# Attention kernel: rounds of narrow matmuls grouped in pairs and one triple instead of standing singly

**Profiler page.** The page is one execution under the profiler, slowest core; times in us unless marked ns, Lnnn a source line. Parts: engine busy times, 40 slices in busy tenths (PEclk is TensorE's granted clock), DMA queues, the critical chain, the costliest instruction groups (busy, mean ns, idle before and its releaser), DMA issues. The chain is left out here.

```text
span 6610.9 us, 110105 instructions
## 1 busy us (share of the span) xinstructions
PE 5919.1 (90%) x30544; PEld 2208.9 (33%) x30544; DVE 4756.4 (72%) x6624; ACT 3535.9 (53%) x4150; POOL 4823.2 (73%) x2345
## 2 busy tenths in 40 slices
PE   8999998787899999878799999987879999998786
PEld 2222222455322222245432222224543222222454
DVE  6777773787777777378777777737877777773786
ACT  4555555454465656545446555554544555555453
POOL 2888885688288888568828888846982888884788
PEclk8999999898899999989889999998988999999898
DMA  0000000000000000000000000000000000000000
GB/s 29 0 0 0 0 0 0 1 0 0 26 0 0 0 0 0 0 1 0 1 26 0 0 0 0 0 0 1 0 6 20 0 0 0 0 0 0 1 0 13
DMA packets 7117, 21.81 MB, mean 3 GB/s; under 512 B 2592, under 2 KB 2720, under 8 KB 6816
## 3 DMA queue, kind: packets, MB, share of 16 engines
q1 hardware_dynamic: 6944, 19.62, 0.8%
HBM read 10.96 MB, written 8.39 MB: 3 GB/s over the span
## 5 line engine op out<-in xcount | busy, mean ns | idle before, releaser
L1018 DVE TENSOR_REDUCE arena<-ps 128x1 f32<-128x512 f32 x4096 | 2656.6, 688 | 821.7 <-PE ps L397 793.7
L803 ACT ACTIVATE arena<-ps 128x1024 f32<-128x1024 f32 x2048 | 2044.2, 1024 | 1275.2 <-PE ps L407 1269.1
L1247 POOL TENSOR_TENSOR arena<-arena 128x1024 f32<-128x1024 f32 x640 | 1505.8, 2353 | 563.4 <-PE ps L425 354.8
L1251 POOL TENSOR_TENSOR arena<-arena 128x1024 f32<-128x1024 f32 x640 | 1508.9, 2358 | 98.5 <-ACT arena L803 57.7
L397 PE MATMUL ps<-arena 96*128 (+1 forms) x4096 | 1492.9, 396 | 31.9 <-DVE arena L1018 27.1
L422 PE MATMUL ps<-arena 128*32 128x512 f32 x8192 | 1490.9, 606 | 21.3 <-POOL arena L1251 20.5
L425 PE MATMUL ps<-arena,cst 128*32 128x512 f32 x2816 | 1473.2, 606 | 0.0
L407 PE MATMUL ps<-arena 98*128 (+1 forms) x4096 | 1218.5, 384 | 124.5 <-ACT arena L803 124.5
L1282 POOL TENSOR_TENSOR arena<-arena 128x1024 f32<-128x1024 f32 x448 | 847.6, 1913 | 201.7 <-DVE ps L1141 195.9
L397 PEld LDWEIGHTS ps<-arena 96*128 (+1 forms) x4096 | 396.2, 97 | 1550.3 <-DVE arena L1018 989.5
L898 ACT ACTIVATE ps<-ps 128x1024 f32<-128x1024 f32 x448 | 431.4, 1007 | 673.4 <-PE ps L605 673.1
(11 more groups left out here) (113 smaller groups left out, 5169.6 us busy)
## 6 DMA issues: line engine op xcount, KB each, us to landing
x<-x_in SPq DMA_DIRECT2D x16, 512.0 KB, 7.5
out<-arena SPq DMA_DIRECT2D x16, 512.0 KB, 7.1
arena<-arena SPq DMA_DIRECT2D x256, 1.0 KB
cst<-consts_in SPq DMA_DIRECT2D x1, 2320.5 KB, 9.0
arena<-raw_in SPq DMA_DIRECT2D x1, 192.0 KB, 9.0
```

Of the source, the lines that this page charges most:

```text
L803: nc.scalar.activation(p32[:, u % NB, :], src, ACT.Exp, scale=SCALE).then_inc(s_p32, 1)
L1018: nc.vector.tensor_reduce(mx[:, m:m + 1], ps[:, bank, :], AX.X, ALU.max).then_inc(s_red, 1)
L1247: nc.gpsimd.tensor_tensor(acc[:, g % 2, :], p32[:, u % NB, :], p32[:, (u + 1) % NB, :], ALU.add).then_inc(s_pair, 1)
L1251: nc.gpsimd.tensor_tensor(acc[:, g % 2, :], acc[:, g % 2, :], p32[:, (u + 2) % NB, :], ALU.add).then_inc(s_acc, 1)
```

**Starting point.**

| engine | busy us | share of the span |
|---|---|---|
| TensorE matmul | 5919.1 | 90% |
| VectorE | 4756.4 | 72% |
| GpSimd | 4823.2 | 73% |
| ScalarE | 3535.9 | 53% |

**Task.**

```python
n = h * w                                   # 4096 pixels, HEADS = 4, HD = 32
scores = jnp.einsum('bhdn,bhdm->bhnm', q, k) * scale
attn = jax.nn.softmax(scores, axis=-1)
out = jnp.einsum('bhnm,bhdm->bhdn', attn, v)
out = jnp.einsum('bchw,oc->bohw', out.reshape(b, c, h, w), proj_w) + proj_b[None, :, None, None]
x = x + out
```

**Patch.** Before, rounds stand one to a step, in the middle of the step's maxima (the last three in step 15, with a maximum ahead of each). Afterwards every step issues all its maxima first; rounds come in pairs at the end of steps 4, 7, 10 and 13, and the last three (8, 9, 10) at the end of step 0 of the next tile. The number of maxima per step changes, the turn moves from step 1 to step 2, and ScalarE reads the output bank of the last tile after steps 4, 6 and 8 instead of 1, 4 and 6. The loops of TensorE take step 0 of the next tile into the body of this one. The work itself is the same.

```diff
@@ -48,32 +48,27 @@
 TILES = 4 * NCH
 GROUPS_J = 6
 ROUNDS = 11
-READ_SUMS = (1, 4, 6)
+READ_SUMS = (4, 6, 8)
 EPS = 1e-5
 QS = 16.0
 SCALE = 1.0 / (QS * QS * float(np.sqrt(HD)))
 ROW = 256.0
 
 
-def step_order(u):
-
-    counts = {"R": (3, 2, 2), "first": (1, 1, 1), "last": (3, 2, 0, 3)}
-    n = counts["first"][u] if u < 3 else counts["last"][u - 12] if u >= 12 else counts["R"][u % 3]
-    lo = sum(len([m for m in step_order(v) if not isinstance(m, str)]) for v in range(u))
-    maxima = list(range(lo, lo + n))
-    if u == UNITS - 1:
-        return [maxima[0], "R8", maxima[1], "R9", maxima[2], "R10"]
-    if u < 3 or u % 3 == 2:
-        return maxima
-    before = 2 if n == 3 else 1
-    return maxima[:before] + [f"R{2 * (u // 3 - 1) + u % 3}"] + maxima[before:]
+MAXIMA = (2, 2, 1, 2, 3, 2, 2, 3, 1, 2, 3, 1, 2, 3, 2, 1)
+ROUNDS_AT = {4: (0, 1), 7: (2, 3), 10: (4, 5), 13: (6, 7), UNITS: (8, 9, 10)}
+
+
+def maxima_of(u):
+
+    lo = sum(MAXIMA[:u])
+    return list(range(lo, lo + MAXIMA[u]))
 
 
 def ring_order():
 
-    behind = {1: ["turn", "none"], 8: ["spread"], 11: ["project"]}
-    return [what for u in range(UNITS) for what in
-            [m for m in step_order(u) if not isinstance(m, str)] + behind.get(u, [])]
+    behind = {2: ["turn", "none"], 8: ["spread"], 11: ["project"]}
+    return [what for u in range(UNITS) for what in maxima_of(u) + behind.get(u, [])]
 
 
 RING = ring_order()
@@ -328,13 +323,14 @@
 
         def heads(eng, body):
 
-            body(0, 0, True, True, True)
+            body(0, 0, (True, True, True), (False, True, True))
             for h in range(HEADS):
-                lo, hi = max(h * NCH, 1), min((h + 1) * NCH, NJ - 2)
+                lo, hi = max(h * NCH, 1), min((h + 1) * NCH, NJ - 3)
                 with eng.Fori(0, hi - lo) as t:
-                    body(t + lo, h, False, True, True)
-            body(NJ - 2, HEADS - 1, False, True, False)
-            body(NJ - 1, HEADS - 1, False, False, False)
+                    body(t + lo, h, (False, True, True), (False, True, True))
+            body(NJ - 3, HEADS - 1, (False, True, True), (False, True, False))
+            body(NJ - 2, HEADS - 1, (False, True, False), (False, False, False))
+            body(NJ - 1, HEADS - 1, (False, False, False), None)
 
 
         @block.tensor
@@ -458,25 +454,38 @@
                 for u in range(LAG):
                     scores(0, u, 0)
 
-                def attend(j, h, first, has_next, has_max):
+                def step(j, u, flags, rounds=()):
+
+                    first, has_next, has_max = flags
                     J = b * NJ + j
                     real = ring_real(first, has_next, has_max)
-                    for u in range(UNITS):
-                        if u + LAG < UNITS:
-                            scores(j, u + LAG, head_base(j))
-                        elif has_next:
-                            scores(j + 1, u + LAG - UNITS, head_base(j + 1))
-                        for what in step_order(u):
-                            if isinstance(what, str):
-                                pv_round(j, h, int(what[1:]))
-                            elif has_max:
-                                max_tile(j + 2, what, head_base(j + 2), *in_ring(b, j, what, real))
-                        if u == 1 and has_next:
-                            turn_max(J + 1, *in_ring(b, j, "turn", real))
-                        if u == 8 and not first:
-                            spread_sums(J - 1, *in_ring(b, j, "spread", real))
-                        if u == 11 and not first:
-                            out_project(J - 1, *in_ring(b, j, "project", real))
+                    if u + LAG < UNITS:
+                        scores(j, u + LAG, head_base(j))
+                    elif has_next:
+                        scores(j + 1, u + LAG - UNITS, head_base(j + 1))
+                    for m in maxima_of(u):
+                        if has_max:
+                            max_tile(j + 2, m, head_base(j + 2), *in_ring(b, j, m, real))
+                    for r in rounds:
+                        pv_round(*r)
+                    if u == 2 and has_next:
+                        turn_max(J + 1, *in_ring(b, j, "turn", real))
+                    if u == 8 and not first:
+                        spread_sums(J - 1, *in_ring(b, j, "spread", real))
+                    if u == 11 and not first:
+                        out_project(J - 1, *in_ring(b, j, "project", real))
+
+                def attend(j, h, flags, behind):
+
+                    for u in range(1, UNITS):
+                        step(j, u, flags, [(j, h, r) for r in ROUNDS_AT.get(u, ())])
+                    behind_it = [(j, h, r) for r in ROUNDS_AT[UNITS]]
+                    if behind is None:
+                        for r in behind_it:
+                            pv_round(*r)
+                    else:
+                        step(j + 1, 0, behind, behind_it)
+                step(0, 0, (True, True, True))
                 heads(pe, attend)
                 tail = b * RING_IMAGE + RING_FIRST + NJ * len(RING)
                 spread_sums(b * NJ + NJ - 1, RB3[0], tail + 1)
@@ -1071,10 +1080,10 @@
                         chunk_max(J + 1, RING_START + b * RING_IMAGE + RING_FIRST + j * len(RING))
                         dve.wait_ge(s_cneg, J + 2)
                     for u in range(UNITS):
-                        for m in step_order(u):
-                            if has_max and not isinstance(m, str):
+                        for m in maxima_of(u):
+                            if has_max:
                                 reduce_tile(j + 2, m, bank(m))
-                        if u == 1 and has_next:
+                        if u == 2 and has_next:
                             max_rows(J + 1, bank("turn"))
                         if u == 8 and not first:
                             scale_sums(J - 1, bank("spread"))
```

**Predicted.** TensorE's order set the time before; grouped, it was expected to wait for VectorE through three PSUM banks. Losses of 0.6, twice 0.1 and little change gave about 0.8 us a tile, about 100 us over 128 tiles: 6715 us, range 6625 to 6800.

**Outcome.** Change in run time: +2.3%.

The changed kernel takes 6771.76 us (median of four runs, 6760.06 to 6774.57), the kernel before 6617.33 us beside it; the ratio is 1.0233 (95% interval 1.0219 to 1.0246). It is slower by 154 us. The execution that was profiled took 6760.06 us, its span is 6758.3 us.

What follows compares the result with a forecast made beforehand.

Steps and rivals of the forecast that it cites:

- The cause that it named: In attention, during a pair of about 1.85 us no maximum is made; VectorE has at most three tiles stored, then restarts late.
- The stretch with seven maxima and a pair: Three attention steps with seven maxima and two joined rounds: 5.7 us against 5.1 before, 0.6 us lost.
- A reduction was put at 0.64 us: VectorE's time per maxima tile in attention, from seven reductions in 4.49 us; three of them delay the fourth's start to 2.78.
- the stretches with the spread and the projection matmul: Two further stretches of each attention tile, said to lose perhaps 0.1 us each.
- Around the tile's end: End of each attention tile, where TensorE already waits over 1 us: little change expected.
- The saving of the grouping: Joined rounds on TensorE: six times 0.18, or 1.1 us a tile, saved if TensorE stays the bound.
- The other outcome that it weighed: VectorE's idle time in attention absorbs the bursts, TensorE stays the bound: 1.1 us x 128 tiles off, 6475 us; faster 0.18.

**Why the prediction was right, and where its size was off.**

The prediction was slower, by about 100 us; slower by 154 us was measured. The cause that it named is the main cause of the outcome: while two rounds follow one another (1.85 us) no maximum is made, VectorE works off its three tiles and runs dry, and afterwards TensorE has to wait, because a fourth maximum needs a bank that VectorE has not yet freed. Two experiments show it. With VectorE's reductions halved in both kernels (256 of the 512 columns) the grouping is faster by 114 us instead of slower by 154; and with three of the four pairs taken apart again, and nothing else changed, the kernel falls from 6771.76 to 6585.87 us.

- The stretch with seven maxima and a pair was worked out at 5.7 us against 5.1 before: restart of VectorE, three reductions, the last maximum, the pair. It measured 5.66 against 5.11. This step held. A reduction was put at 0.64 us there, from seven in 4.49 us, but the last of those had to wait for its matmul (begun at 634.56, and a result is taken up about 0.43 us after that); without a break they follow one another every 0.60 us.
- For the stretches with the spread and the projection matmul the prediction allowed a loss of 0.1 us each. They lost 0.16 and 0.22, though each has one maximum less than before (six instead of seven, 0.22 us each); for the same work that is about 0.38 and 0.44, an estimate. VectorE is idle for 1.30 to 1.38 us behind the pair there as well. These terms were guessed instead of worked out, and the moved maxima were not counted.
- Around the tile's end the prediction said "little change", as TensorE waits there over 1 us anyway. From round 6 to round 0 of the next tile the time went from 12.65 to 12.96 us. By stretches this is the term that was mis-sized most, 0.31 us a tile or 40 of the 54 us that were missing. But the two maxima that left the stretches before stand here now (13 instead of 11, at least 0.44 us); without them, by that estimate, the tile's end would have gained about 0.13 us. TensorE waited for an exponential here before, and hardly does so now (the kernel before, then the changed one):

```profile
624.91 0.60 PE L407 MATMUL ps<-arena 98*128 x2 [0.95 <-ACT arena L803]
```

```profile
639.92 0.60 PE L403 MATMUL ps<-arena 98*128 x2 [0.20 <-ACT arena L812]
```

  In its place come waits for VectorE, of which the kernel before had one of 0.17 us; behind the triple of the changed kernel:

```profile
645.89 0.60 PE L403 MATMUL ps<-arena 98*128 x2
646.80 0.39 PE L393 MATMUL ps<-arena 96*128 x1 [0.31 <-DVE arena L1027]
647.36 0.39 PE L393 MATMUL ps<-arena 96*128 x1 [0.17 <-DVEq L1046]
...
648.82 0.39 PE L393 MATMUL ps<-arena 96*128 x1 [0.18 <-DVE arena L1027]
```

  Eight maxima and the turn of the row maxima stand here in a row with no round between them, and TensorE waits for VectorE in each of the three rows with a bracket. With halved reductions the same stretch takes 12.27 us in the changed kernel and 12.62 in the one before; so the halving takes 0.69 us off here where it had taken 0.03. With the triple's rounds one to a step again, 0.20 us a tile came back in this stretch (23 us in the kernel), and the three waits stayed. What the new numbers of maxima, the moved turn and the later reading of the sums each do by themselves, no run shows.
- The saving of the grouping was put at 1.1 us a tile if TensorE stayed the bound. With halved reductions the grouped tile is 0.95 us shorter. That is near, but it is not joined rounds alone: TensorE's shorter wait for an exponential is in it too. In the kernel as it is the waits for VectorE hide the saving: halving the reductions takes 2.49 us a tile off the changed kernel and only 0.30 off the one before.
- The other outcome that it weighed, that VectorE's idle time (a quarter of the stretch) would absorb the bursts, didn't happen. That idle time lies behind the pairs, where there is nothing to reduce, and TensorE could not run ahead into it: from 300 to 900 us its matmuls for the maxima waited for VectorE 119 times, against 20 before. No run changed the number of banks, so what a longer ring would give is open.

With 0.55, 0.16, 0.22 and 0.31 in place of 0.6, 0.1, 0.1 and nothing, the sum is 1.24 us a tile. That the forecast came within 54 us rests on the one stretch that was worked out; the other three terms were all too small.

**What to carry to other kernels.**

Grouping like matmuls saves the switches between them, but it also makes bursts, and a short ring between two engines lets the producer run ahead only by as many results as it has banks. Work out one period by hand: how long the consumer lives on a full ring (here three reductions, about 2 us), how long the producer does something else (1.85 us of rounds, then 0.44 of scores, then a matmul and its way to the consumer), and how many results the producer may make before it needs a freed bank. A consumer that is 70% busy, as VectorE is here, can still set the time. A cheap test is to make the consumer's work smaller in both kernels: if the order of the two turns round, the consumer's pace behind the ring is the cause. And when two schedules are compared stretch by stretch, count the work in each stretch first: here one maximum more or less was worth about as much as the difference.

**What the runs showed of the hardware.**

A round of four narrow matmuls, 32 columns wide, costs more when it stands alone. Alone it took 1.00 us up to the next matmul in the kernel before (632.90 to 633.90), and it started 0.31 us after a maximum that itself needs 0.22; in the changed kernel a second round behind the first adds only 0.85 us (1.85 for two). So one change of the kind of matmul, there and back, costs about 0.2 us. The Trainium skill, TensorEngine Tiling (Array Packing), section Tiling Modes, says that changing the tiling mode, and not just the tile, drains TensorE. The trace agrees in so far as each such change costs time; it does not show whether a drain is what makes up the 0.2 us.

Reductions on VectorE follow one another closer than their records are long: seven took 4.28 us without a break in the changed kernel, so (4.28 - 0.69) / 6 = 0.60 us from one to the next, where one record is 0.68 to 0.69 us. Halving the columns from 512 to 256 took 0.27 us off a record of 0.69; by an estimate from these two sizes, about 0.15 us of a record doesn't depend on the columns.
